# Dealing a state-space tile's TensorE work out over its steps, and ScalarE's carry copies first

## Chip, core and metric

One NeuronCore of a Trainium2 chip. The metric is the device time of one launch in microseconds; the kernel before takes 13555.56 us (median of 3 runs, 13552.48 to 13592.16).

## What is computed

Eight images of 64 x 64 tokens with 96 channels go through a group norm and a VMamba-like layer, then a linear attention and an 8-bit feed-forward layer. The work that the change touches is the selective scan of the first layer: four directions `k` over the 4096 tokens (row order, column order, and both reversed), 192 channels, 16 states each:

```
x_dbl = einsum('bkdl,kcd->bkcl', xs, x_proj_w)      # dts, Bs, Cs
delta = softplus(einsum(dts, dt_proj_w) + dt_proj_b)
step:  dA = exp(delta * A);  h = dA * h + (delta * u) * B;  y = sum_n h * C
out_y = y + xs * D            # the four directions are summed
```

## The kernel before

**Tiles and units.** An image's scan is 16 tiles: tile `s` is direction `k = s // 4`, a quarter of 1024 tokens. In directions 1 and 3 (tiles 4 to 7 and 12 to 15) the tokens are in column order, so an access pattern over `xa`, `xb`, `y0` or `y1` takes every 64th element; in the others it is contiguous. In a tile there are 24 units: units 0 to 15 are the 16 states of the first 128 channels (half 0), units 16 to 23 hold two states each of the last 64 channels (half 1). Fifteen tiles of an image have a successor in it, 120 in all.

**A unit's way through the engines.** TensorE spreads the unit's row of B over the partitions (`spread_b`, L567, two bf16 matmuls into a pair of PSUM banks), VectorE multiplies it by delta times x (`mult`, L1145), ScalarE computes the decay (L862, or L858 into PSUM), VectorE scans (L1163), GpSimd multiplies the state by C (`product`, L1359), and TensorE sums the products into y (`sum_y`, L592 in half 0, L594 in half 1; an f32 matmul shows as two records, one half of a unit). Every fourth unit (2, 6, 10, ...) has no spread and no `mult`: GpSimd makes its new state (L1369) from a B loaded by DMA, and its decay (L858) lies in the PSUM pair. Here "scan 8", "mult 8", "product 8" are the instructions of unit 8. VectorE's order in a group of four units from `a` is mult a, mult a+1, scan a, scan a+1, mult a+3, scan a+2, scan a+3.

**What sets the order.** Each engine's program is written out by hand over steps `v` = 0 to 23 of a tile; an engine runs its list in order and waits on semaphores. On TensorE step `v` issues the spread of a unit two or three ahead (for v mod 4 = 0, 2, 3; it waits for scan `v`, which frees the PSUM pair) and then the sums that lag four or five steps. Steps 0 and 1 carry three pieces (one 512-column half of a unit) each, step 2 one, step 3 three, step 4 none, then from step 5 on about one and three in turn, step 20 none. There are two banks for y (6, 7) and two (4, 5) that the projection and the delta product share.

**The next tile's preparation** is threaded through the current one: `project` (TensorE, L532 and L534, four f32 products) at step 4; `take_projection` (ScalarE, L819, L823) at 6; `rests` (GpSimd, L1331) after product 7; `middle` (ScalarE, L827, L828) at 8; `low` (VectorE, L1115, SBUF and SBUF to SBUF) after scan 11; `project_dt` of half 0 (TensorE, L548, L549) at 12, its softplus (ScalarE, L835, L837) at 14, `finish_delta` (VectorE, L1127) after mult 19; `project_dt` of half 1 at 18, its softplus at 19, its `finish_delta` after scan 23. SyncE's queue stores the projection to DRAM (after unit 12's load) and loads the C and B rows, 512 KB to a unit, waiting for `y_summed` and `scan_done`.

**The y of the other directions** (`earlier_y`, L577): before the first sum of each half, at steps 5 and 21, TensorE writes both banks from `y0` or `y1` (or from x times D in direction 0) with `start=True`; the sums then accumulate. It stands behind a wait for `y_taken`, ScalarE's copy of the half before (`take_y`, L877, at steps 4 and 20).

**ScalarE's carry copies** (`keep_states`, L869) save the last state of two units for the next tile; scan `u` + 4 waits for them, since four state buffers rotate. In an even step they come after that step's decays.

Of the kernel before, what the change touches and what calls it, by code (L numbers as in the profile page):

```python
# [34 lines left out]
P = 128  # L35
# [3 lines left out]
DH = D - P  # L39
# [8 lines left out]
U0, U1 = NS, NS // 2  # L48
U = U0 + U1
# [78 lines left out]
def bass_vmamba_attn_ffn(nc, x, out, w):  # L128
    with ExitStack() as ctx:
# [343 lines left out]
        def _(pe):  # L473
# [46 lines left out]
            group_stats(0)  # L520
            conv(0, range(16))

            def project(m, tile):

                if tile.s == 0:

                    pe.wait_ge(conv_act, m * PER["conv_act"] + 16)
                    pe.wait_ge(in_copied, m * PER["in_copied"] + 16)
                else:
                    pe.wait_ge(delta_ready, m * PER["delta_ready"] + tile.s * 2)  # L530
                for q in range(2):
                    pe.matmul(bank(MB + q), wx0[:, tile.k, :], tile_of(xa, slice(0, P), tile.k, tile.pos, q, 2),  # L532
                              start=True, stop=False)
                    mm = pe.matmul(bank(MB + q), wx1[:, tile.k, :],  # L534
                                   tile_of(xb, slice(0, DH), tile.k, tile.pos, q, 2), start=False, stop=True)
                mm.then_inc(proj_ready, 1)

            def project_dt(m, tile, half):


                if half == 0:
                    pe.wait_ge(stack_ready, m * PER["stack_ready"] + tile.s + 1)
                else:
                    pe.wait_ge(delta_ready, m * PER["delta_ready"] + tile.s * 2 + 1)
                rows, cols = slice(96, 96 + NDT), slice(half * P, (half + 1) * P)
                for q in range(2):
                    src = stack[rows, tile.s % 2, q * T:(q + 1) * T]
                    pe.matmul(bank(MB + q), wdt1[rows, tile.k, cols], src, start=True, stop=False)  # L548
                    mm = pe.matmul(bank(MB + q), wdt2[rows, tile.k, cols], src, start=False, stop=True)  # L549
                mm.then_inc(dt_ready, 1)  # L550


            project(0, start)
            project_dt(0, start, 0)
            project_dt(0, start, 1)

            def image(b, more):

# [12 lines left out]
                def earlier_y(tile, half):  # L571
# [4 lines left out]
                    for q in range(2):  # L576
                        pe.matmul(ps[rows, YB + q, :], w_, tile_of(buf, rows, tile.k, tile.pos, q, 2),  # L577
                                  start=True, stop=False)

                def sum_y(tile, u, parts):  # L580

                    half = half_of(u)
                    if u in (0, U0) and 0 in parts:
                        if tile.s * 2 + half > 0:
                            pe.wait_ge(y_taken, b * PER["y_taken"] + tile.s * 2 + half)
                        pe.sem_inc(passed, 1)
                        earlier_y(tile, half)
                    pe.wait_ge(p_done, b * PER["p_done"] + tile.s * U + u + 1)
                    for q in parts:
                        p = cp[:, u % CR, q * T:(q + 1) * T]  # L590
                        if half == 0:
                            m = pe.matmul(bank(YB + q), ident[:, :], p, start=False, stop=(u == U0 - 1))  # L592
                        else:
                            m = pe.matmul(ps[0:DH, YB + q, :], fold[:, :], p, start=False, stop=(u == U - 1))  # L594
                    if 1 in parts:
                        m.then_inc(y_summed, 1)

# [27 lines left out]
                spread_b(start, 1, None)  # L625
                for tile in tiles:
                    nxt = tiles[tile.s + 1] if tile.s + 1 < TILES else None
                    for v in range(U):
                        step(tile.s * U + v)
                        if nxt is not None:  # L630
                            if v == 4:
                                project(b, nxt)
                            if v == 12:
                                project_dt(b, nxt, 0)
                            if v == 18:
                                project_dt(b, nxt, 1)
                for v in range(UNITS, UNITS + 4):
                    step(v)


                pe.wait_ge(y_taken, b * PER["y_taken"] + 2 * TILES)
# [115 lines left out]
                                          start=(m_ == 0), stop=(m_ == HM - 1))  # L757
                    m.then_inc(f2_ready, 1)
                if more:
                    project(b + 1, start)  # L760
                    project_dt(b + 1, start, 0)
                    project_dt(b + 1, start, 1)

                    pe.wait_ge(f_rounded, b * PER["f_rounded"] + 8)

# [6 lines left out]
        def _(act):  # L772
# [73 lines left out]
            def image(b, more):  # L846
# [481 lines left out]
        def _(pool):  # L1328
# [22 lines left out]
            def image(b, more):  # L1351
# [20 lines left out]
                for tile in tiles:  # L1372
                    nxt = tiles[tile.s + 1] if tile.s + 1 < TILES else None
                    for v in range(U):
                        product(tile, v)
                        if nxt is not None:
                            if v == 7:
                                rests(b, nxt)
                            if v == 18:
                                delta_x(b, nxt, 0)  # L1380
                            if v == 23:
                                delta_x(b, nxt, 1)
                        t, u = unit(tile.s * U + v + 3)
                        if t is not None and is_p(u):
                            new_state(t, u)
# [109 lines left out]
```

## Time and profile before

| | |
|---|---|
| median of three runs | 13555.56 us |
| profiled execution | 13562.66 us |
| its span | 13560.5 us |
| mean granted TensorE clock | 0.869 |
| busy: VectorE, TensorE records, GpSimd, ScalarE | 85%, 82%, 74%, 41% |
| largest wait of VectorE | 826.7 us, before L1145, for L567 |

An engine's busy share is the time in which an instruction of it is recorded; matmul ends are modelled, so TensorE's is not its share at peak. "Granted clock" 1.00 is 2.4 GHz and 0.50 is 1.2 GHz. A record "x2" joins two instructions that follow one another, and its time is that of both.

### The profile page before, as it was taken

How to read it: one execution, taken by the hardware profiler on the slowest of the kernel's cores; microseconds unless marked ns; L12 is line 12 of the kernel's file. 1: busy time of each engine (PE TensorE's matmuls, PEld its weight loads, DVE VectorE, ACT ScalarE, POOL GpSimd, SP SyncE). 2: the span in 40 equal slices, each digit the busy share in tenths (PEclk: the TensorE clock that was granted, in tenths of full speed). 3: DMA queues.
4: the chain of work that ended last, by engine and by line, in shares of the span. 5: the costliest groups of instructions: out<-in, count | busy, mean ns of one | idle time of the engine just before them, and what ended most of it. 6: DMA issues, size and time to landing. Idle time of an engine off the chain costs nothing.

```text
span 13560.5 us, 105836 instructions
## 1 busy us (share of the span) xinstructions
PE 11123.4 (82%) x26416; PEld 4046.0 (30%) x26416; DVE 11462.3 (85%) x7614; ACT 5595.9 (41%) x6947; POOL 10054.9 (74%) x4420
## 2 busy tenths in 40 slices
PE   6888888888788887888878888788887888878887
PEld 2222332223322233222332223322232222422223
DVE  7898788987889878898788987889878898788986
ACT  3444344443444434444344443444434444344443
POOL 4888558885588855888558885688846888478884
PEclk8888888888888888898888888889888898888887
DMA  3555436554355543565436653456534565345652
GB/s 108 179 179 175 133 104 180 179 177 125 108 178 180 177 123 111 177 183 174 120 117 183 178 179 109 126 178 186 174 101 136 177 181 176 96 145 178 181 176 84
DMA packets 587163, 2078.44 MB, mean 153 GB/s; under 512 B 86860, under 2 KB 87404, under 8 KB 583334
## 3 DMA queue, kind: packets, MB, share of 16 engines
q1 hardware_dynamic: 586502, 2071.12, 50.5%
q8 instruction: 233, 3.82, 0.1%
q14 instruction: 428, 3.51, 0.1%
HBM read 2041.42 MB, written 29.36 MB: 153 GB/s over the span
## 4 chain that ended last, share of the span: by engine, by line
PE 38%; DVE 28%; issue 26%; ACT 6%; DVEq 1%; POOL 1%; DMA 0%; SPq 0%; ACTq 0%; POOLq 0%
DVE work L1163 17%; PE ps L592 10%; DVE ps L1145 5%; PE ps L577 4%; PE ps L567 4%; PE ps L594 4%; ACT ps L858 3%; PE ps L534 3%; PE ps L532 3%; DVE ps L1105 2%; PE ps L677 1%; PE ps L676 1%; PE ps L548 1%; ACT y L877 1%; PE ps L661 1%
## 5 line engine op out<-in xcount | busy, mean ns | idle before, releaser
L1359 POOL TENSOR_TENSOR work<-work 128x1024 f32<-128x1024 f32 x3072 | 7268.4, 2386 | 1349.2 <-DVE work L1163 1320.6
L592 PE MATMUL ps<-work,ident 128*128 128x512 f32 x8192 | 4287.4, 658 | 0.0
L1163 DVE TENSOR_TENSOR_SCAN work<-work,carry,ps 128x1024 f32<-128x1024 f32 x1728 | 3975.2, 2328 | 2.8
L1145 DVE TENSOR_TENSOR ps<-both,ps 128x1024 f32<-128x1024 f32 x2304 | 2765.5, 1216 | 843.8 <-PE ps L567 826.7
L567 PE MATMUL ps<-stack,sel_b 96*128 96x512 bf16 x4608 | 1548.2, 421 | 1956.3 <-DVE work L1163 1922.0
L862 ACT ACTIVATE work<-both,a_neg 128x1024 f32<-128x1024 f32 x2304 | 2604.9, 1144 | 504.1 <-DVE work L1163 478.4
L858 ACT ACTIVATE ps<-both,a_neg 128x1024 f32<-128x1024 f32 x768 | 857.9, 1117 | 3772.6 <-DVE work L1163 3772.3
L592 PEld LDWEIGHTS ps<-work,ident 128*128 128x128 f32 x8192 | 1737.9, 213 | 1797.8 <-issue 1550.1
L594 PE MATMUL ps<-work,fold 128*64 128x512 f32 x4096 | 2044.2, 636 | 0.0
L1369 POOL TENSOR_TENSOR work<-both,work 128x1024 f32<-128x1024 f32 x768 | 1803.5, 2348 | 6.1 <-POOL both L1342 3.3
L1163 DVE TENSOR_TENSOR_SCAN work<-ps,carry,work 128x1024 f32<-128x1024 f32 x576 | 1353.0, 2349 | 176.1 <-ACT carry L869 120.0
L567 PEld LDWEIGHTS ps<-stack,sel_b 96*128 96x128 bf16 x4608 | 314.1, 100 | 3846.1 <-DVE work L1163 3341.7
L1395 POOL CAST work<-work 128x512 fp8e5<-128x512 f16 x192 | 116.7, 645 | 1722.6 <-DVE work L1296 1718.5
L1163 DVE TENSOR_TENSOR_SCAN work<-work,ps 128x1024 f32<-128x1024 f32 x576 | 1289.7, 2266 | 1.0
L877 ACT COPY y<-ps 128x1024 f32<-128x1024 f32 (+1 forms) x256 | 375.4, 1466 | 1297.2 <-PE ps L594 866.7
L594 PEld LDWEIGHTS ps<-work,fold 128*64 128x64 f32 x4096 | 526.1, 143 | 1264.8 <-issue 1063.1
L577 PE MATMUL ps<-y,ident 128*128 128x512 f32 (+1 forms) x768 | 608.1, 923 | 129.6 <-ACT y L877 129.6
L835 ACT ACTIVATE dt<-ps 128x1024 f32<-128x1024 f32 x256 | 261.0, 1020 | 765.7 <-PE ps L549 765.7
L1105 DVE SCALAR_TENSOR_TENSOR ps<-work,taps,ps 128x504 f32<-128x504 f32 (+2 forms) x640 | 462.7, 725 | 116.0 <-PE ps L516 52.8
L1331 POOL TENSOR_TENSOR dt<-proj,stack 108x1024 f32<-108x1024 f32 x128 | 272.8, 2132 | 322.8 <-ACT stack L823 322.4
L1163 DVE TENSOR_TENSOR_SCAN work<-ps,work 128x1024 f32<-128x1024 f32 x192 | 439.4, 2289 | 76.2 <-ACT carry L869 42.6
L511 PE MATMUL ps<-padded,wconv 96*128 96x512 f32 x1024 | 491.4, 625 | 1.4 <-ACT xb L805 1.4
(155 smaller groups left out, 8378.3 us busy)
## 6 DMA issues: line engine op xcount, KB each, us to landing
work<-bc SPq DMA_DIRECT2D x2560, 512.0 KB, 4.2
work<-bc SPq DMA_DIRECT2D x2560, 256.0 KB, 5.7
bc<-proj SPq DMA_DIRECT2D x128, 128.0 KB, 4.6
both<-in_x SPq DMA_DIRECT2D x8, 1536.0 KB, 9.6
work<-in_x SPq DMA_DIRECT2D x8, 1536.0 KB, 6.4
out<-y SPq DMA_DIRECT2D x8, 1536.0 KB, 5.1
y<-in_conv_w SPq DMA_DIRECT2D x1, 864.0 KB
sel_b<-in_sel_b SPq DMA_DIRECT2D x1, 576.0 KB
```

Of the source, the lines that this page charges most:

```text
L567: m = pe.matmul(bank(2 * x_pair(u) + q), sel_b[:, u, :], stack[0:96, tile.s % 2, q * T:(q + 1) * T], start=True, stop=True)
L577: pe.matmul(ps[rows, YB + q, :], w_, tile_of(buf, rows, tile.k, tile.pos, q, 2), start=True, stop=False)
L592: m = pe.matmul(bank(YB + q), ident[:, :], p, start=False, stop=(u == U0 - 1))
L594: m = pe.matmul(ps[0:DH, YB + q, :], fold[:, :], p, start=False, stop=(u == U - 1))
L858: act.activation(pair(2 * x_pair(u)), src, ACT.Exp, scale=scale).then_inc(dp_ready, 1)
L862: act.activation(da[:, v_index(u) % DR, :], src, ACT.Exp, scale=scale).then_inc(da_ready, 1)
L877: act.copy(tile_of(y1 if half else y0, rows, tile.k, tile.pos), shaped(pair(YB, DH if half else P), tile.k)).then_inc(y_taken, 1)
L1105: dve.scalar_tensor_tensor(out=dst, in0=src, scalar=taps[:, t, tap:tap + 1], in1=dst, op0=ALU.mult, op1=ALU.add).then_inc(conv_tap, 1)
L1145: dve.tensor_tensor(x_, du[:, half_of(u), :], x_, ALU.mult).then_inc(mult_done, 1)
L1163: dve.tensor_tensor_scan(scan_order(h[:, u % HR, :], tile.k), scan_order(decay, tile.k), scan_order(new, tile.k), 0.0 if tile.first else c ...
L1359: pool.tensor_tensor(c_, h[:, u % HR, :], c_, ALU.mult).then_inc(p_done, 1)
L1369: pool.tensor_tensor(x_, du[:, half_of(u), :], x_, ALU.mult).then_inc(xp_ready, 1)
```

## The change

On TensorE the four projection products are issued at steps 0, 2 and 4 (one, one, two), the delta product of half 0 at steps 12 and 13, that of half 1 at step 20, and the earlier y piece by piece at steps 8 and 10 (half 0), 22 and the next tile's 1 (half 1), accumulating into banks that the first sum has started. ScalarE copies the carries ahead of a step's decays, and its `middle` and second softplus stand one and three steps later. GpSimd's `rests` stands behind product 8.

```diff
-                for q in range(2):
-                    pe.matmul(bank(MB + q), wx0[:, tile.k, :], tile_of(xa, slice(0, P), tile.k, tile.pos, q, 2),
-                              start=True, stop=False)
-                    mm = pe.matmul(bank(MB + q), wx1[:, tile.k, :],
-                                   tile_of(xb, slice(0, DH), tile.k, tile.pos, q, 2), start=False, stop=True)
-                mm.then_inc(proj_ready, 1)
+                for piece in pieces:
+                    q = piece // 2
+                    if piece % 2 == 0:
+                        pe.matmul(bank(MB + q), wx0[:, tile.k, :],
+                                  tile_of(xa, slice(0, P), tile.k, tile.pos, q, 2), start=True, stop=False)
+                    else:
+                        mm = pe.matmul(bank(MB + q), wx1[:, tile.k, :],
+                                       tile_of(xb, slice(0, DH), tile.k, tile.pos, q, 2), start=False, stop=True)
+                if 3 in pieces:
+                    mm.then_inc(proj_ready, 1)
...
-                    for q in range(2):
-                        pe.matmul(ps[rows, YB + q, :], w_, tile_of(buf, rows, tile.k, tile.pos, q, 2),
-                                  start=True, stop=False)
+                    pe.matmul(ps[rows, YB + q, :], w_, tile_of(buf, rows, tile.k, tile.pos, q, 2),
+                              start=False, stop=False)
...
-                        pe.sem_inc(passed, 1)
-                        earlier_y(tile, half)
...
-                            m = pe.matmul(bank(YB + q), ident[:, :], p, start=False, stop=(u == U0 - 1))
+                            m = pe.matmul(bank(YB + q), ident[:, :], p, start=(u == 0), stop=(u == U0 - 1))
...
                     for v in range(U):
                         step(tile.s * U + v)
+                        if prv is not None and v == 1:
+                            earlier_y(prv, 1, 1)
                         if nxt is not None:
+                            if v in (0, 2):
+                                project(b, nxt, (v // 2,))
                             if v == 4:
-                                project(b, nxt)
-                            if v == 12:
-                                project_dt(b, nxt, 0)
-                            if v == 18:
-                                project_dt(b, nxt, 1)
+                                project(b, nxt, (2, 3))
+                            if v in (12, 13):
+                                project_dt(b, nxt, 0, (v - 12,))
+                            if v == 20:
+                                project_dt(b, nxt, 1, range(2))
+                        if v in (8, 10):
+                            earlier_y(tile, 0, (v - 8) // 2)
+                        if v == 22:
+                            earlier_y(tile, 1, 0)
...
-                        decays(tile.s * U + v + 2)
                         if v % 2 == 0:
                             t, u = unit(tile.s * U + v - 2)
                             if t is not None:
                                 keep_states(t, u)
+                        decays(tile.s * U + v + 2)
...
-                            if v == 8:
+                            if v == 9:
                                 middle(b, nxt)
                             if v == 14:
                                 softplus(b, nxt, 0)
-                            if v == 19:
+                            if v == 22:
                                 softplus(b, nxt, 1)
...
                         if nxt is not None:
-                            if v == 7:
+                            if v == 8:
                                 rests(b, nxt)
```

## Rows read from the trace of the kernel before

**Rows 1.** The page, busy us (share of the span) and instructions of each engine
```profile
PE 11123.4 (82%) x26416; PEld 4046.0 (30%) x26416; DVE 11462.3 (85%) x7614; ACT 5595.9 (41%) x6947; POOL 10054.9 (74%) x4420
```

**Rows 2.** Waits of VectorE: us in total, times, longest us
```profile
DVE ps L1145 <- PE ps L567: 826.7, 394, 6.8
...
DVE work L1163 <- ACT carry L869: 162.6, 467, 2.4
...
DVE work L1163 <- ACT ps L858: 50.4, 73, 2.0
```

**Rows 3.** Timeline, mult 8: start, us, instruction [idle before <-releaser]
```profile
203.87 1.23 DVE L1145 TENSOR_TENSOR ps<-both,ps 128x1024 f32<-128x1024 f32 x1 [6.52 <-PE ps L567]
...
13218.55 2.52 DVE L1145 TENSOR_TENSOR ps<-both,ps 128x1024 f32<-128x1024 f32 x2 [5.99 <-PE ps L567]
```

**Rows 4.** Timeline, TensorE in a tile in column order
```profile
5601.23 1.88 PE L532 MATMUL ps<-xa,wx 128*128 128x512 f32 x2
...
5608.94 3.78 PE L577 MATMUL ps<-y,ident 128*128 128x512 f32 x4
```

**Rows 5.** Windows: us, PE, PEld, DVE, ACT, POOL busy, granted clock, DMA, GB/s
```profile
5601.30:5604.60 3.30, 3.30 (x5) 0.42 (x3) 3.06 (x3) 2.45 (x4) 3.30 (x2) 1.00 0.78 293
5604.70:5611.40 6.70, 6.70 (x8) 2.14 (x8) 4.04 (x2) 2.81 (x5) 5.96 (x4) 0.50 0.03 10
...
5234.90:5263.30 28.40, 15.34 (x21) 3.87 (x20) 24.62 (x14) 12.10 (x15) 23.88 (x12) 0.50 0.06 20
```

**Rows 6.** Timeline, start of a tile in row order that begins at 6027.88
```profile
6033.08 5.36 PE L594 MATMUL ps<-work,fold 128*64 128x512 f32 x12
...
6038.49 0.61 PE L567 MATMUL ps<-stack,sel_b 96*128 96x512 bf16 x2
...
6040.59 2.33 DVE L1145 TENSOR_TENSOR ps<-both,ps 128x1024 f32<-128x1024 f32 x2
...
6045.67 1.02 PE L532 MATMUL ps<-xa,wx 128*128 128x512 f32 x2
...
6049.78 1.98 PE L577 MATMUL ps<-y,ident 128*128 128x512 f32 x4
```

**Rows 7.** Timeline, mult 21, first and last of the launch
```profile
248.73 1.23 DVE L1145 TENSOR_TENSOR ps<-both,ps 128x1024 f32<-128x1024 f32 x1 [1.06 <-PE ps L567]
...
13262.64 1.23 DVE L1145 TENSOR_TENSOR ps<-both,ps 128x1024 f32<-128x1024 f32 x1 [2.14 <-PE ps L567]
```

**Rows 8.** L1115: ns min/median/max; then its group, busy us, mean ns, idle
```profile
L1115 DVE TENSOR_TENSOR stack<-dt,stack x128: 1222/1310/6149, 160.5 to 13231.6; 38x1024 bf16<-38x1024 f32 x128
...
L1115 DVE TENSOR_TENSOR stack<-dt,stack 38x1024 bf16<-38x1024 f32 x128 | 291.8, 2279 | 110.7 <-ACT stack L828 107.0
```

**Rows 9.** Timeline, a long L1115 and GpSimd around it
```profile
6064.87 2.36 POOL L1359 TENSOR_TENSOR work<-work 128x1024 f32<-128x1024 f32 x1
6066.95 5.97 DVE L1115 TENSOR_TENSOR stack<-dt,stack 38x1024 bf16<-38x1024 f32 x1
...
6067.18 2.35 POOL L1359 TENSOR_TENSOR work<-work 128x1024 f32<-128x1024 f32 x1
...
6069.49 2.34 POOL L1369 TENSOR_TENSOR work<-both,work 128x1024 f32<-128x1024 f32 x1
```

**Rows 10.** Timeline, a short L1115, in a tile in column order
```profile
5716.37 5.66 POOL L1359 TENSOR_TENSOR work<-work 128x1024 f32<-128x1024 f32 x2 [1.29 <-DVE work L1163]
...
5718.56 1.25 DVE L1115 TENSOR_TENSOR stack<-dt,stack 38x1024 bf16<-38x1024 f32 x1
```

**Rows 11.** Timeline, GpSimd's rests
```profile
6055.84 2.14 POOL L1331 TENSOR_TENSOR dt<-proj,stack 108x1024 f32<-108x1024 f32 x1
```

**Rows 12.** Timeline, mult 16 in the tile of rows 9
```profile
6087.49 2.52 DVE L1145 TENSOR_TENSOR ps<-both,ps 128x1024 f32<-128x1024 f32 x2 [1.62 <-PE ps L567]
```

**Rows 13.** Timeline, VectorE in an image's last tile, which copies no carries
```profile
6580.20 4.58 DVE L1163 TENSOR_TENSOR_SCAN work<-work,carry,ps 128x1024 f32<-128x1024 f32 x2
...
6586.06 2.35 DVE L1163 TENSOR_TENSOR_SCAN work<-ps,carry,work 128x1024 f32<-128x1024 f32 x1 [0.15 <-ACT ps L858]
```

More of the change, by code:

```diff
@@ L521, in _, with project @@
             conv(0, range(16))
-            def project(m, tile):
-                if tile.s == 0:
+            def project(m, tile, pieces):
+                if 0 not in pieces:
+                    pass
+                elif tile.s == 0:
                     pe.wait_ge(conv_act, m * PER["conv_act"] + 16)
@@ L530, in project, with project_dt @@
                     pe.wait_ge(delta_ready, m * PER["delta_ready"] + tile.s * 2)
-                for q in range(2):
-                    pe.matmul(bank(MB + q), wx0[:, tile.k, :], tile_of(xa, slice(0, P), tile.k, tile.pos, q, 2),
-                              start=True, stop=False)
-                    mm = pe.matmul(bank(MB + q), wx1[:, tile.k, :],
-                                   tile_of(xb, slice(0, DH), tile.k, tile.pos, q, 2), start=False, stop=True)
-                mm.then_inc(proj_ready, 1)
-            def project_dt(m, tile, half):
-                if half == 0:
+                for piece in pieces:
[8 more added lines that the diff above has]
+                    mm.then_inc(proj_ready, 1)
+            def project_dt(m, tile, half, parts):
+                if 0 not in parts:
+                    pass
+                elif half == 0:
                     pe.wait_ge(stack_ready, m * PER["stack_ready"] + tile.s + 1)
@@ L545, in project_dt @@
                 rows, cols = slice(96, 96 + NDT), slice(half * P, (half + 1) * P)
-                for q in range(2):
+                for q in parts:
                     src = stack[rows, tile.s % 2, q * T:(q + 1) * T]
@@ L549, in project_dt @@
                     mm = pe.matmul(bank(MB + q), wdt2[rows, tile.k, cols], src, start=False, stop=True)
[L550 to L555, printed above, removed]
+                if 1 in parts:
+                    mm.then_inc(dt_ready, 1)
+            project(0, start, range(4))
+            project_dt(0, start, 0, range(2))
+            project_dt(0, start, 1, range(2))
             def image(b, more):
@@ L569, in spread_b, with earlier_y @@
                     m.then_inc(b_ready, 1)
-                def earlier_y(tile, half):
+                def earlier_y(tile, half, q):
                     rows = slice(0, DH) if half else slice(0, P)
@@ L575, in earlier_y @@
                                else (y1 if half else y0, ident[rows, rows]))
-                    for q in range(2):
-                        pe.matmul(ps[rows, YB + q, :], w_, tile_of(buf, rows, tile.k, tile.pos, q, 2),
-                                  start=True, stop=False)
+                    pe.matmul(ps[rows, YB + q, :], w_, tile_of(buf, rows, tile.k, tile.pos, q, 2),
+                              start=False, stop=False)
                 def sum_y(tile, u, parts):
@@ L591, in sum_y @@
                         if half == 0:
-                            m = pe.matmul(bank(YB + q), ident[:, :], p, start=False, stop=(u == U0 - 1))
+                            m = pe.matmul(bank(YB + q), ident[:, :], p, start=(u == 0), stop=(u == U0 - 1))
                         else:
-                            m = pe.matmul(ps[0:DH, YB + q, :], fold[:, :], p, start=False, stop=(u == U - 1))
+                            m = pe.matmul(ps[0:DH, YB + q, :], fold[:, :], p, start=(u == U0), stop=(u == U - 1))
                     if 1 in parts:
@@ L627, in image @@
                     nxt = tiles[tile.s + 1] if tile.s + 1 < TILES else None
+                    prv = tiles[tile.s - 1] if tile.s else None
                     for v in range(U):
                         step(tile.s * U + v)
+                        if prv is not None and v == 1:
+                            earlier_y(prv, 1, 1)
                         if nxt is not None:
+                            if v in (0, 2):
+                                project(b, nxt, (v // 2,))
                             if v == 4:
-                                project(b, nxt)
-                            if v == 12:
-                                project_dt(b, nxt, 0)
-                            if v == 18:
-                                project_dt(b, nxt, 1)
+                                project(b, nxt, (2, 3))
[7 more added lines that the diff above has]
+                            earlier_y(tile, 1, 0)
                 for v in range(UNITS, UNITS + 4):
                     step(v)
+                    if v == UNITS + 1:
+                        earlier_y(tiles[-1], 1, 1)
                 pe.wait_ge(y_taken, b * PER["y_taken"] + 2 * TILES)
@@ L759, in image @@
                 if more:
-                    project(b + 1, start)
-                    project_dt(b + 1, start, 0)
-                    project_dt(b + 1, start, 1)
+                    project(b + 1, start, range(4))
+                    project_dt(b + 1, start, 0, range(2))
+                    project_dt(b + 1, start, 1, range(2))
                     pe.wait_ge(f_rounded, b * PER["f_rounded"] + 8)
```

## The prediction

> **What bounds the kernel now.** I read the busy times first [rows 1]: VectorE is busy 85% of the span, GpSimd 74%, TensorE's records 82%, and none is full. What VectorE does in its idle time is in its waits [rows 2]: inside the scan loop it waits 826.7 us for TensorE's spread of B (line 567) before a multiply, and 162.6 + 50.4 us for ScalarE (carry copy, decay) before a scan. Over 120 tiles that is some 8.5 us of a tile of about 89. A pair of scans or multiplies follows at 2.26 and 1.13 a piece [rows 6, 13], so 24 scans, 18 multiplies, two L1127 and one short L1115 make a floor of 78.
>
> Where the 826.7 us fall is read from VectorE's timeline. Calling the multiply of unit u "mult u": mult 8 waits in each of the 120 tiles that have a successor, 490 us together (first and last of them in [rows 3]): about 6.2 where the next tile is in column order (8 tiles of an image) or the tile is the first of an image, 2.4 once, 0.6 in the others. TensorE is then still in the projection (step 4) and the "earlier y" of step 5, in front of the spread for unit 8. Mult 21 waits 120 times, 235 us together (first and last in [rows 7]): the delta product of step 18 (L548, L549) stands before the spread for unit 21. The remaining 102 us are 58 before mult 16, the rest at a tile's first multiplies.
>
> Two things set what those TensorE pieces cost. One projection piece (one f32 product, two records) takes 1.03 us in row order (four pieces from 6045.67 to 6049.78) [rows 6], and 1.9 to 2.0 in column order, at a granted clock of 1.00, the 2.4 GHz level [rows 4, 5]; one earlier-y piece 0.9 against 1.85 (L577 x4 is two of them, 1.98 and 3.78 with the last record's drain) [rows 4, 6]. And in an image's first 28 us the clock is 0.50 throughout (1.2 GHz) after TensorE had mostly waited [rows 5].
>
> There is a second cost inside VectorE's busy time. L1115 ("low") takes 1.22 to 6.15 us, 291.8 together [rows 8]. It is the only instruction of the scan loop with two inputs in SBUF. In 27 of the 120 tiles it takes about 6.0: it starts at 6066.95 while GpSimd's product 10 still runs to 6067.23, and then waits through product 11 and the new state after it, two more instructions, until GpSimd has nothing left to start [rows 9]. Where product 10 ended up to 0.25 us after low's start it went first and took 1.25 to 1.4 (product 11 then takes 3.3) [rows 10]; where it ended later, it lost every time in the looped images. So the loser is decided by whether GpSimd's next instruction is already waiting when the port comes free.
>
> **The change, part by part.**
> (a) Mult 8. Step 4 keeps two of four projection pieces, step 5 loses its earlier y. Column order: spread 7, 3.9 of projection and 1.7 of sums fit into the 5.7 us from scan 4's end to scan 6's. The wait goes. What is late next is the sum of unit 0 if the clock falls to 0.50 behind the column-order pieces, as it does at 5604.7 now [rows 5]: 3.4 us in place of 1.7, about 2.4 at mults 8 and 9; I charge half of it in 64 tiles, 77, and 3.5 in each first tile, 28. Bounds 0 and 180. Term: -490 + 105 = -385.
> (b) Mult 21. The delta product goes to step 20, where no sum is due and the next spread is two scans off. Log of half 1 moves to ScalarE's step 22; its end falls 11.5 us after scan 19, the L1127 that needs it is due 12.6 after: hidden with 1.1 to spare. Term -235 (bounds -235 and -180).
> (c) Carry copies first. They no longer stand between the decay and the third scan of each group of four, whose wait shrinks from 0.24 to what a tile without copies shows, 0.15 [rows 13]. 768 such scans at 0.15 are 115 against 213: -98. If the wait of scan 22 stays (ScalarE's take of y in step 20 sits before it), -50.
> (d) The tile's start. From scan 0's end TensorE has now spread 3 and six sum pieces, L594 x12, 5.36 us, and is done 0.05 us before scan 2 ends (6033.08 to 6038.49) [rows 6]; mult 4 can spare 1.5 us more, mult 5, whose spread waits for scan 3, only 0.4. Here the change puts a projection piece into step 0, an earlier-y piece into step 1 and a projection piece into step 2. Row order: 1.03 + 0.9 shifts spread 4 by 1.9, mult 4 by 0.25; then 0.9 of sum and 1.05 of projection stand before spread 5, mult 5 waits 1.3. Together 1.55. Column order both: 1.95 + 1.85 shift spread 4 by 3.6, mult 4 waits 2.1, and 0.9 + 1.95 before spread 5 make 2.2: 4.3. An image has 4 tiles of 1.55, 4 mixed ones of 3.35, 4 of 4.3, 2 of 2.45, and 0.95 in the first and last: 42.6. Term: +340 for 8 images. Lower bound +150 (row-order prices everywhere), upper +420 (clock at 0.50).
> (e) Rests. GpSimd's L1331, 2.1 us [rows 11], goes from behind product 7 to behind product 8, ScalarE's casts of it one step later. Now product 7, rests and a new state run in the time in which VectorE waits for mult 8, and GpSimd stands idle 1.29 us before product 10 in the column-order tiles [rows 10]. Afterwards, from scan 8's end: products 8, 9, 10 at 2.33 and rests at 2.1 are 9.1 us; VectorE's scan 9, mult 11, wait 0.15, scans 10 and 11 are 2.26 + 1.13 + 0.15 + 4.53 = 8.1. So product 10 ends 1.0 to 1.1 us after low starts, in every tile, whatever waited before mult 8, and product 11 is ready behind it. By rows 9 low then waits through product 10's last 1.1, product 11 (2.31), the new state (2.35), and takes 1.09 itself: 6.85 us. 120 x 6.85 = 822 against 282 now (291.8 less the eight starts of images at 1.22): +540. The other end is that low gets the port when product 10 ends: 2.2 us, 120 x 2.2 = 264, -18. I take the first: those 27 tiles have exactly this state, and none in it went the other way. The Trainium skill, page "SBUF — State Buffer", section "Who interferes with whom", says that a VectorE instruction with two SBUF inputs contends with a GpSimd one that reads SBUF, which the trace agrees with (5.97 against 1.25), and that issue order decides who blocks; by that rule low, issued ahead of product 11, would be next. Rows 9 speak against it; it is the first rival below.
> (f) Mult 16. After a long low TensorE comes back late and slow to its sums, and mult 16 waits 1.62 [rows 12]. Splitting the delta product of half 0 over steps 12 and 13 leaves the same work before the spread for unit 16. 120 x 1.6 = 192 against 58: +134; with a short low 0.
> No instruction is added or dropped; DMA issues keep their places and their semaphores; the projection's wait, now in step 0, is for a VectorE result of the tile before.
>
> **Sum.** -385 - 235 - 98 + 340 + 540 + 134 = +296. The profiled execution took 13562.7 (span 13560.5), 7 above the median of the three runs: 13859 for a profiled one, 13852 against the median. I forecast 13850, +2.2%.
>
> **Rivals.**
> A, faster: low goes next once product 10 ends. (e) becomes -18, (f) 0: the sum is -385 - 235 - 98 + 340 - 18 = -396, 13160. It decides at the port alone: below about 4.4 us for low on average the change pays. For it: low has been waiting longest. Against: rows 9.
> B, a mixture: in the 64 column-order tiles stalls between scans 8 and 11 of over 0.9 us (a slow clock before spread 11) bring product 10's end inside 0.26 us, as now. Each such tile saves 5.6 + 1.6 less the stall, 6.1: -390, so -94 in all, 13460. For it: the clock does fall there now. Against: what falls before scan 8 doesn't help, since rests follow product 8.
> C, no difference: half of (d) is absorbed by waits that exist (-170) and scan 22 and mult 16 come out better (-120): 13560.
> D, worse: (d) at 0.50 clock and 2.4 at mults 8 and 9 everywhere: 14000.
>
> **Numbers.** Forecast 0.55 (its own range 13650 to 13950), A 0.20, B 0.12, C 0.08, D 0.05. Faster by over 0.3% (what a measurement here can tell from nothing): A, most of B, a sliver of C, 0.32; within it 0.08; slower 0.60. The range reaches into A because it is the largest other case: 13100 to 13950.
>
> **What would show it.** (a), (b): no wait for L567 before mults 8 and 21, total well under 826.7. (c): ScalarE waits before scans near 115. (d): waits before mults 4 and 5, 1.5 in row order, over 4 in column order. (e): L1115 at a median near 6.85, group near 830 us; at 2.2 rival A holds. (f): 1.6 before mult 16. The forecast is wrong if L1115's group stays under 500 us.

## Result and profile after

The changed kernel takes 14013.33 us (median of 4 runs, 14011.81 to 14018.74) against 13565.38 beside it: ratio 1.0328, 95% interval 1.0310 to 1.0346. It is slower, as forecast, but by 3.3% where 2.2% was forecast, and it lies 63 us above the top of the range.

VectorE's busy time rose from 11462.3 [rows 1] to 12031.8 us, while nothing was added to it. Of these 569.5 us, 543.4 are `low`. The page after (busy us, share, instructions), its group of L1162 (`mult`, L1145 before) and of L1132 (`low`, L1115 before), and `low` in the view of one line (ns min/median/max):

```profile
PE 11226.4 (80%) x26416; PEld 3965.1 (28%) x26416; DVE 12031.8 (86%) x7614; ACT 5583.3 (40%) x6947; POOL 9970.1 (71%) x4420
...
L1162 DVE TENSOR_TENSOR ps<-both,ps 128x1024 f32<-128x1024 f32 x2304 | 2784.6, 1218 | 786.9 <-PE ps L576 766.2 <-POOL both L1359 5.1
...
L1132 DVE TENSOR_TENSOR stack<-dt,stack 38x1024 bf16<-38x1024 f32 x128 | 835.2, 6525 | 110.7 <-ACT stack L845 106.9
...
L1132 DVE TENSOR_TENSOR stack<-dt,stack x128: 1222/6838/7417, 161.1 to 13633.3; 38x1024 bf16<-38x1024 f32 x128
...
DVE ps L1162 <- PE ps L576: 766.2, 542, 3.8
...
DVE work L1180 <- ACT carry L886: 90.7, 296, 1.6
...
DVE work L1180 <- ACT ps L875: 39.6, 170, 1.1
```

`low` went from 291.8 to 835.2 us, and its median from 1.31 to 6.84 [rows 8]. The wait for TensorE before multiplies fell only from 826.7 [rows 2] to 766.2: it moved. A timeline of one row-order tile after (it begins at 6201.89) shows where to. Its start (columns as in rows 6):

```profile
6200.92 1.97 PE L585 MATMUL ps<-y,ident 64*64 64x512 f32 x2
...
6202.82 1.03 PE L576 MATMUL ps<-stack,sel_b 96*128 96x512 bf16 x2
...
6203.78 4.08 PE L600 MATMUL ps<-work,fold 128*64 128x512 f32 x6
6203.89 1.23 DVE L1162 TENSOR_TENSOR ps<-both,ps 128x1024 f32<-128x1024 f32 x1 [0.77 <-PE ps L576]
...
6211.05 1.12 PE L536 MATMUL ps<-xa,wx 128*128 128x512 f32 x2
...
6216.47 1.23 DVE L1162 TENSOR_TENSOR ps<-both,ps 128x1024 f32<-128x1024 f32 x1 [0.91 <-PE ps L576]
...
6243.55 6.73 DVE L1132 TENSOR_TENSOR stack<-dt,stack 38x1024 bf16<-38x1024 f32 x1
...
6246.85 2.35 POOL L1386 TENSOR_TENSOR work<-both,work 128x1024 f32<-128x1024 f32 x1
...
6255.11 1.03 PE L576 MATMUL ps<-stack,sel_b 96*128 96x512 bf16 x2 [8.35 <-DVE work L1180]
...
6255.94 5.27 PE L598 MATMUL ps<-work,ident 128*128 128x512 f32 x6
...
6265.62 2.52 DVE L1162 TENSOR_TENSOR ps<-both,ps 128x1024 f32<-128x1024 f32 x2 [2.38 <-PE ps L576]
```

The earlier-y piece of step 22 (L585, 1.97 us) ends behind scan 23, so the spread of unit 1 is late, and mult 1 waits 0.77. Six sum records take 4.08 and 5.27 us where six take 2.74 at a granted clock of 1.00. In windows over the first and over the second (columns as in rows 5):

```profile
6202.80:6207.80 5.00, 5.00 (x10) 1.18 (x9) 4.23 (x4) 0.00 (x0) 5.00 (x3) 0.64 0.20 73
6255.94:6261.20 5.26, 5.26 (x8) 1.74 (x7) 5.02 (x4) 2.28 (x3) 3.97 (x3) 0.52 0.06 26
```

I summed VectorE's idle time ahead of each position of the tile over the launch, before and after, against the prediction's terms. Of the 451.6 us between the spans (13560.5 and 14012.1), the scan phases hold +420.1, the tail behind the last scan +44.3, and the stretches between images -13.4.

| term | forecast | measured | from |
|---|---|---|---|
| (a) mult 8 | -385 | -470 | 489.7 to 19.7 |
| (b) mult 21 | -235 | -221 | 234.6 to 13.5 |
| (c) waits of scans | -98 | -91 | 256.1 to 164.9 |
| (d) mults 0, 1, 4, 5 | +340 | +475 | 47.4 to 522.6 |
| (e) `low`, 120 tiles | +540 | +543 | 282.0 to 825.4 |
| (f) mult 16 | +134 | +152 | 58.0 to 210.1 |
| end of the scans, last image | none | +44 | 206.7 to 251.0 |

Terms (a) to (f) add up to +388. The other 32 of the scan phases' 420 lie in small differences between neighbouring records and have no term. The last line is no wait of VectorE in a tile. Behind the last scan TensorE idles 1.95 us for ScalarE's last y, before and after. First before, then after:

```profile
13367.42 1.13 PE L644 MATMUL ps<-y,ones_d 128*128 128x512 f32 x2 [1.95 <-ACT y L877]
...
13367.40:13527.40 160.00, 124.97 (x427) 75.77 (x428) 75.38 (x94) 48.08 (x79) 0.00 (x0) 0.70 0.02 9
```

```profile
13773.66 2.01 PE L661 MATMUL ps<-y,ones_d 128*128 128x512 f32 x2 [1.95 <-ACT y L894]
...
13773.70:13933.70 160.00, 144.01 (x256) 60.06 (x257) 52.15 (x67) 35.23 (x56) 0.00 (x0) 0.50 0.02 9
```

The same idle time ends at a clock of 1.00 before (1.13 us for two records) and at 0.50 after, and there it stays for 160 us, though TensorE is busy 90% of them. In the other seven images of the profiled execution of after it stayed up.

### The profile page after: what moved, and what is told of

It reads as the page before. It is cut to its first block, busy times and chain, and to the rows that moved or that the text cites. A ratio compares the mean times of both kernels' runs of the same rounds, so it can differ in the third digit from the quotient of the medians.

```text
span 14012.1 us, 105828 instructions
## 1 busy us (share of the span) xinstructions
PE 11226.4 (80%) x26416; PEld 3965.1 (28%) x26416; DVE 12031.8 (86%) x7614; ACT 5583.3 (40%) x6947; POOL 9970.1 (71%) x4420
## 4 chain that ended last, share of the span: by engine, by line
PE 38%; issue 26%; DVE 25%; ACT 5%; POOL 4%; DVEq 1%; DMA 0%; SPq 0%; POOLq 0%; ACTq 0%
DVE work L1180 16%; PE ps L600 10%; PE ps L598 8%; PE ps L576 5%; DVE ps L1162 4%; POOL work L1376 3%; ACT ps L875 3%; PE ps L585 3%; DVE ps L1122 2%; PE ps L539 1%; PE ps L536 1%; PE ps L694 1%; PE ps L693 1%; PE ps L678 1%; DVE stack L1132 1%
## 5 line engine op out<-in xcount | busy, mean ns | idle before, releaser
L1376 POOL TENSOR_TENSOR work<-work 128x1024 f32<-128x1024 f32 x3072 | 7179.1, 2359 | 1854.7 <-DVE work L1180 1796.4
L576 PE MATMUL ps<-stack,sel_b 96*128 96x512 bf16 x4608 | 1602.1, 434 | 2451.0 <-DVE work L1180 2418.6
L1162 DVE TENSOR_TENSOR ps<-both,ps 128x1024 f32<-128x1024 f32 x2304 | 2784.6, 1218 | 786.9 <-PE ps L576 766.2
L600 PE MATMUL ps<-work,fold 128*64 128x512 f32 x4096 | 2151.4, 658 | 10.2 <-ACT y L894 9.0
L1132 DVE TENSOR_TENSOR stack<-dt,stack 38x1024 bf16<-38x1024 f32 x128 | 835.2, 6525 | 110.7 <-ACT stack L845 106.9
L585 PE MATMUL ps<-y,ident 128*128 128x512 f32 (+1 forms) x768 | 646.0, 929 | 0.0
```

Of the source, the lines that this page charges most:

```text
L576: m = pe.matmul(bank(2 * x_pair(u) + q), sel_b[:, u, :], stack[0:96, tile.s % 2, q * T:(q + 1) * T], start=True, stop=True)
L600: m = pe.matmul(ps[0:DH, YB + q, :], fold[:, :], p, start=(u == U0), stop=(u == U - 1))
L1132: dve.tensor_tensor(stack[rows, tile.s % 2, :], rest[rows, :], stack[rows, tile.s % 2, :], ALU.subtract).then_inc(stack_ready, 1)
L1162: dve.tensor_tensor(x_, du[:, half_of(u), :], x_, ALU.mult).then_inc(mult_done, 1)
L1376: pool.tensor_tensor(c_, h[:, u % HR, :], c_, ALU.mult).then_inc(p_done, 1)
```

## Experiments

Ratios are against the kernel before, run beside on the same chip, with their 95% intervals. "Scan phases" is the sum over the images from the first multiply to the last scan: 11229.0 us before, 11649.1 after.

### Is it where the rests stand?

The changed kernel with the rests and `middle` one step earlier again:

```diff
-                            if v == 8:
+                            if v == 7:
                                 rests(b, nxt)
...
-                            if v == 9:
+                            if v == 8:
                                 middle(b, nxt)
```

> The changed kernel with GpSimd's rests back behind product 7 and ScalarE's middle back in step 8. Theory 'no stall left': what makes low lose the port is that GpSimd has 13.8 us of work from scan 7's end to product 10's end (four products... product 7, rests, a new state, products 8, 9, 10) against 12.9 us on VectorE once mult 8 no longer waits, wherever rests stands; low stays near 6.6 us in nearly all tiles and the time within 0.5% of the changed kernel (about 13980). Rival 'place of rests': low is back at 1.3 us in most tiles and the time falls to about 13320.

Measured: 14217.84 us, 1.0500 (1.0471 to 1.0529). The scan phases fell by 104 us, but the group of `low` is still 738.7 us, mean 5771 ns: long in 103 of the 120 tiles, short in 17. The total missed the 0.5% expected, and that is the clock behind the scans: it was down behind all eight images' scans (behind one in the changed kernel), and the stretches between images grew by 320 us. So the rests' place is not by itself what costs `low` its port.

The other way round, the kernel before with that edit alone:

```diff
-                            if v == 7:
+                            if v == 8:
                                 rests(b, nxt)
...
-                            if v == 8:
+                            if v == 9:
                                 middle(b, nxt)
```

> The kernel before with only rests behind product 8 and middle in step 9. Theory: from scan 8's end GpSimd has 9.1 us to product 10's end against 8.1 on VectorE whatever mult 8 waited, so low takes about 6.85 us in all 120 tiles (group near 830 us), mult 16 waits 1.6 more in 90 of them, and the time goes up by 543 + about 100 to some 14200. Rival 'it needs mult 8's wait gone too': low stays as it was, 13565.

Measured: 14241.09 us, 1.0527 (1.0501 to 1.0552). One line of its trace:

```profile
L1115 DVE TENSOR_TENSOR stack<-dt,stack x128: 1221/6632/7151, 160.3 to 13903.0; 38x1024 bf16<-38x1024 f32 x128
```

Mult 8 and mult 21 wait as before, and `low` is long in the tiles all the same (group 812.4 us). The scan phases are 687 us above the kernel before, 521 of them `low` and 100 the wait of mult 16. Together: the rests behind product 8 without the rest of the change, or the rest of the change without them, each makes `low` long in most or all tiles.

The records of the kernel before say what was different there. In its 93 short tiles product 10 ended 0.16 to 0.32 us after `low` began; in all 120 tiles of the changed kernel it is 0.93 to 1.72 us. GpSimd had not run dry in these 93: product 11 followed product 10 without idle time, `low` went first and product 11 took the longer time [rows 10]. So a ready instruction of GpSimd is not enough to hold `low` back; it also lost only where product 10 kept it waiting for longer (the border is at 0.26 us in images 0 to 6, between 0.32 and 0.36 in the last). Why it lies there, no run shows.

### Who gets the port?

The changed kernel, GpSimd made to wait for `low` ahead of product 11:

```diff
                     for v in range(U):
+                        if nxt is not None and v == 11:
+                            pool.wait_ge(stack_ready, b * PER["stack_ready"] + nxt.s + 1)
+                            pool.sem_inc(passed, 1)
                         product(tile, v)
```

> The changed kernel, in which GpSimd's product 11 waits until low has written its result, so that nothing of GpSimd's is ready when product 10 frees the port. Theory 'the port goes to GpSimd as long as its next instruction is ready': low takes about 2.2 us (1.1 until product 10 ends, 1.09 itself), its group is near 275 us in place of 835, the waits before mult 16 fall from 210 to under 60, and the scan stages together from 11649 to about 10880; the launch 13250, or 13560 if the clock falls at the ends of the scans. Rival 'low is slow by itself when GpSimd has been busy': it stays near 6.9.

Measured: 13401.68 us, 0.9898 (0.9878 to 0.9919). The line of `low`, and one of its tiles:

```profile
L1132 DVE TENSOR_TENSOR stack<-dt,stack x128: 1222/2243/2806, 159.6 to 13057.2; 38x1024 bf16<-38x1024 f32 x128
...
5978.25 4.67 POOL L1376 TENSOR_TENSOR work<-work 128x1024 f32<-128x1024 f32 x2
...
5981.89 2.11 DVE L1132 TENSOR_TENSOR stack<-dt,stack 38x1024 bf16<-38x1024 f32 x1
...
5984.26 2.35 POOL L1376 TENSOR_TENSOR work<-work 128x1024 f32<-128x1024 f32 x1 [1.34 <-DVE stack L1132]
...
5988.83 0.74 PE L576 MATMUL ps<-stack,sel_b 96*128 96x512 bf16 x2 [3.73 <-DVE work L1180]
...
5989.36 4.35 PE L598 MATMUL ps<-work,ident 128*128 128x512 f32 x6
...
5998.12 2.52 DVE L1162 TENSOR_TENSOR ps<-both,ps 128x1024 f32<-128x1024 f32 x2 [1.16 <-PE ps L576]
```

`low` starts at 5981.89, product 10 ends at 5982.92, `low` 1.08 later: 2.11 in place of 6.73, with the same instruction at the same moment (product 10 ends 0.94 to 1.72 us after the start of `low`, as in the changed kernel). Only whether GpSimd's next instruction was ready differs. This is the price that rival A had for `low`, and the scan phases fell by 582 us. Mult 16 did not follow: it still waits 183.1 us, where I expected under 60. That is the larger part of what the scan phases missed (11067.5 for 10880) and with them the launch (13250, with the clock up behind the scans, as it was). The rows show why: TensorE idles 3.73 us for scan 12 and then runs six sums in 4.35.

`low` moved to GpSimd itself, behind product 11 (VectorE's call of it goes):

```diff
-                        if nxt is not None and a == 8:
-                            low(b, nxt)
...
+            def low(m, tile):
+                pool.wait_ge(p_done, m * PER["p_done"] + (tile.s - 1) * U + 12)
+                pool.wait_ge(mid_ready, m * PER["mid_ready"] + tile.s * 2 + 2)
+                rows = slice(64, 96 + R)
+                pool.tensor_tensor(stack[rows, tile.s % 2, :], rest[rows, :], stack[rows, tile.s % 2, :],
+                                   ALU.subtract).then_inc(stack_ready, 1)
+                pool.wait_ge(stack_ready, m * PER["stack_ready"] + tile.s + 1)
...
                                 rests(b, nxt)
+                            if v == 11:
+                                low(b, nxt)
```

> The changed kernel with low (the subtraction of L1132) moved from VectorE to GpSimd, behind product 11. Theory: the 825 us of low and the 150 us before mult 16 go, GpSimd has 2.1 us more a tile, which its idle time takes: 13050 to 13150, faster than both kernels. Rival 'GpSimd is the next bound': it has 79 us of work a tile and its lag at product 12 (3.4 us) shows as waits of scans and multiplies for it, 13300 or more.

Measured: 13291.11 us, 0.9822 (0.9781 to 0.9864). On GpSimd the instruction takes 2.12 us in every tile:

```profile
L1348 POOL TENSOR_TENSOR stack<-dt,stack x120: 2119/2124/2131, 214.2 to 12941.6; 38x1024 bf16<-38x1024 f32 x120
```

The scan phases are 10623.9 us, 1025 below after, 605 below before. TensorE's longest idle time between scan 11 and scan 14 is 1.15 us on average, six sums take 2.74 in every tile, and mult 16 waits 0.0. The total missed its 13150 because the clock fell behind the scans in seven images (between images 308 us more than in the kernel before).

### The idle 1.95 us behind the scans

The previous kernel (`low` on GpSimd), with the first six of the products that follow (they need half 0 alone) issued ahead of the wait for the last y:

```diff
-                pe.wait_ge(y_taken, b * PER["y_taken"] + 2 * TILES)
+                pe.wait_ge(y_taken, b * PER["y_taken"] + 2 * TILES - 1)
+                pe.wait_ge(scan_done, b * PER["scan_done"] + UNITS)
+                for c in range(6):
+                    cols = slice(c * T, (c + 1) * T)
+                    pe.matmul(bank(c), ones_d[:, :], y0[:, cols], start=True, stop=False)
+                pe.wait_ge(y_taken, b * PER["y_taken"] + 2 * TILES)
```

> The kernel of x3_low_pool, and TensorE issues six of the layer norm's first sums over y0 before it waits for the last copy of y, so that it has work in the 2 us in which it stood idle at the end of an image's scan. Theory 'the clock falls in that gap': in x3_low_pool the granted clock fell to 0.50 within 1 us of the end of seven images' scans and stayed there for 99 us of dense work, 44 us of an image; without the gap it stays at 1.00, the time between the scans falls by some 310 us to about 1940 in all, and the launch to about 12970. Rival 'the clock there goes by the scan stage before it': the clock falls as before, 13260 to 13290.

Measured: 12924.55 us, 0.9541 (0.9525 to 0.9557); its four runs lie between 12917.99 and 12930.55, those without the filling between 13228.07 and 13318.31. 345.7 of the 346.3 us between the two spans came from the stretches between images; the scan phases differ by 2.7. The end of image 3's scans, with the 99 us that follow, without the filling:

```profile
6469.67 1.50 PE L661 MATMUL ps<-y,ones_d 128*128 128x512 f32 x2 [1.95 <-ACT y L894]
...
L667 PE MATMUL ps<-xa,ones_d 128*128 128x512 f32 x16 | 16.6, 1141 | 0.0
...
6469.70:6568.70 99.00, 98.23 (x112) 25.37 (x113) 35.41 (x52) 31.50 (x57) 0.00 (x0) 0.50 0.07 30
```

and with it:

```profile
6318.00 5.42 PE L662 MATMUL ps<-y,ones_d 128*128 128x512 f32 x12
...
L673 PE MATMUL ps<-xa,ones_d 128*128 128x512 f32 x16 | 9.0, 644 | 0.0
...
6317.00:6416.00 99.00, 95.85 (x259) 49.73 (x257) 48.60 (x73) 42.21 (x86) 0.00 (x0) 0.79 0.08 32
```

The same sixteen records took 1141 ns each at 0.50 and 644 with the gap filled. In 99 us TensorE ran 112 records in the one and 259 in the other, about half of them already of the next, smaller products (96 columns). A busy share of 99% at half the clock is less work than 97% above it. The clock is not at 1.00 for good with the gap filled either: the window's mean is 0.79.

### The tile's start

The changed kernel with the four projection pieces together in step 4 and the earlier y of half 1 in steps 21 and 23:

```diff
-                        if prv is not None and v == 1:
-                            earlier_y(prv, 1, 1)
...
-                            if v in (0, 2):
-                                project(b, nxt, (v // 2,))
                             if v == 4:
-                                project(b, nxt, (2, 3))
+                                project(b, nxt, range(4))
...
-                        if v == 22:
-                            earlier_y(tile, 1, 0)
+                        if v in (21, 23):
+                            earlier_y(tile, 1, (v - 21) // 2)
...
-                    if v == UNITS + 1:
-                        earlier_y(tiles[-1], 1, 1)
```

> The changed kernel with the pieces at a tile's start taken away: the four projection pieces in step 4, the earlier y of half 1 in steps 21 and 23. Theory: the waits of mults 1, 4 and 5 (about 490 us after) go, 180 to 250 come back before mult 8 in the 64 tiles whose successor is in column order, low stays at 825: about 13745. Rival 'the start costs nothing by itself' (TensorE's lateness there is the slow clock of the tile's end): unchanged, 14010.

Measured: 14127.11 us, 1.0444 (1.0419 to 1.0469). The scan phases fell by 193 us: the waits of mults 1 and 4 are gone and 17.9 is left of mult 5's, but mult 8 has 285.1 again and mult 16 has 262. The clock behind the scans fell in every image and took 304 us back.

Only the earlier y of half 1 put back, the projection left where the change has it:

```diff
-                        if prv is not None and v == 1:
-                            earlier_y(prv, 1, 1)
...
-                        if v == 22:
-                            earlier_y(tile, 1, 0)
+                        if v in (21, 23):
+                            earlier_y(tile, 1, (v - 21) // 2)
...
-                    if v == UNITS + 1:
-                        earlier_y(tiles[-1], 1, 1)
```

> The changed kernel with one part of the tile-start edits undone: the earlier y of half 1 goes back to steps 21 and 23, the projection pieces stay in steps 0, 2 and 4. If the terms at the tile's start add up piece by piece as in the prediction: the wait of mult 1 goes (59 to under 15 us), that of mult 4 falls from 233 to 30 to 90 us (the projection piece of step 0 alone, 1.03 or 1.95 us against 1.5 us of slack), that of mult 5 stays at 120 to 200. Scan phases together fall by 170 to 280 us. Rival: a late start of the sums at a slow clock sets these waits, whatever pieces are there; then all three stay within 20% of 59, 233 and 215. The end of an image's scan now has no piece in front of TensorE's idle stretch: if that stretch decides the clock of what follows, up to 44 us an image come on top, some 300 in all.

Measured: 13937.85 us, 1.0268 (1.0236 to 1.0299), with single runs from 13857.65 to 14020.24. Mult 1 waits 0.0, mult 4 52.0, mult 5 204.4 (just above the 200 expected), and the scan phases fell by 253 us. So of the 475 us of term (d) the earlier-y pieces make about half and the projection pieces the other half, almost all of that before mult 5. In the profiled execution (the longest of the four) the clock fell behind the scans in seven of eight images, +261 us between images, which takes back the whole gain. A spread of 163 us among four runs is what some four images at about 44 us would make, and the mean clocks go with it (0.861 in the longest run, 0.866, 0.867, 0.872 in the shortest); that is an inference, as only one run has a trace. This kernel has no earlier-y piece ahead of TensorE's idle 1.95 us, and the clock fell there all the same.

### The carry copies

```diff
-                        if v % 2 == 0:
-                            t, u = unit(tile.s * U + v - 2)
-                            if t is not None:
-                                keep_states(t, u)
                         decays(tile.s * U + v + 2)
+                        if v % 2 == 0:
+                            t, u = unit(tile.s * U + v - 2)
+                            if t is not None:
+                                keep_states(t, u)
```

> The changed kernel with one edit undone: ScalarE's copies of the carry states stand behind the decays of their step again. Theory of the prediction's term (c), copies first shorten the third scan of each group: undoing it gives back about 91 us of scan waits, near 14100. Rival, from the two traces: the third scans still wait 0.24 us in the tiles that have copies, and what shrank was the wait of scan 22, which follows from the softplus of half 1 moved to step 22; then the 24 x 8 x 16 scans wait as before within 10 us together and the time stays within 20 us of 14013.

Measured: 13975.57 us, 1.0315 (1.0297 to 1.0332), runs from 13972.73 to 14016.72. The scan phases are 11655.4 against 11649.1, all scans' waits 172.3 against 164.9. The waits only change their name:

```profile
DVE work L1180 <- ACT carry L886: 136.7, 460, 1.6
...
DVE work L1180 <- ACT ps L875: 14.8, 69, 1.0
```

136.7 + 14.8 = 151.5 here against 90.7 + 39.6 = 130.3 in the changed kernel. The edit is worth about 7 us, not 98; the third scans wait 0.24 us in the median with it and without it. The total missed the 20 us expected: the profiled execution (14016.72) is the longest of the four, and its clock fell behind one image's scans; the other three are some 40 us shorter and have no trace. Scan 22 waits 54.1 here, 56.5 after and 138.5 before: that gain doesn't come from the copies. What else moved on ScalarE is the softplus of half 1, from step 19 to 22; it was not undone by itself, so that this is the cause of scan 22's gain is not shown.

### All that helped, together

`low` on GpSimd, the gap filled, the projection's pieces in steps 3, 4, 4 and 5, the earlier y of half 1 in steps 21 and 23, as above:

```diff
-                            if v in (0, 2):
-                                project(b, nxt, (v // 2,))
-                            if v == 4:
-                                project(b, nxt, (2, 3))
+                            if v in (3, 4, 5):
+                                project(b, nxt, ((0,), (1, 2), (3,))[v - 3])
```

> x5_low_pool_fill with the start of a tile freed: the projection's pieces in steps 3, 4, 4 and 5, the earlier y of half 1 in steps 21 and 23. Theory: the 500 us before mults 1, 4 and 5 go, up to 0.8 us comes back before mult 8 in the 64 tiles with a successor in column order: scan stages 10624 to about 10200, the launch 12550 to 12650. Rival 'GpSimd binds': its 79 us of work a tile holds the stages at 10400 or more and its products show as what scans wait for.

Measured: 12531.43 us (12529.74 to 12532.63), 0.9249 (0.9234 to 0.9265), below the range expected and 7.5% faster than before. Scan phases 10243.7 us, mean clock 0.916, and what is left in VectorE's waits:

```profile
DVE ps L1162 <- PE ps L576: 209.7, 193, 3.1
DVE work L1180 <- ACT carry L886: 85.8, 246, 2.5
DVE work L1180 <- POOL work L1392: 62.1, 77, 1.9
```

The same with GpSimd waiting for VectorE's `low` in place of doing it:

> x7_yield (low on VectorE, product 11 behind it) with the same filled gap and the same freed start as x6_low_pool_fill_start. Theory: 2.2 us a tile on VectorE in place of 2.1 on GpSimd: scan stages about 10450, the launch about 12800, 200 behind x6_low_pool_fill_start. Rival 'GpSimd binds': this one is the faster of the two.

Measured: 12964.47 us, 0.9569 (0.9553 to 0.9585), short of the expected 12800. `low` is short (277.9 us in the tiles), mult 8 waits 172.8 and mult 16 still 152.5. Moving the instruction is worth 433 us more than making its rival wait. The scan phases differ by 437: 278 is `low` itself, now off VectorE, and 152.5 is the wait of mult 16, which the other kernel doesn't have.

## Why the prediction missed

The direction, the term that decides it and its price held; the size missed, by 155 us of the profiled execution (13859 against 14014.0).

- **(e), the port**: +543 against +540. Product 10 ended 0.93 to 1.72 us after the start of `low` in the tiles, and the median is 6.84 against 6.85. GpSimd's wait (`low` 2.24) shows that product 11, ready behind product 10, is what costs it. The prediction's wording, that the loser goes by whether GpSimd's next instruction is already waiting, is not the whole of it: in the 93 short tiles before, product 11 followed without idle time, and `low` still went first. By the Trainium skill, page "SBUF — State Buffer", section "Who interferes with whom", issue order decides who blocks. Those 93 tiles agree (`low` began 0.12 to 0.28 us ahead of product 11 and went first); the changed kernel's 120 disagree, in the form that was rival A: `low` began 1.1 us ahead of product 11 in the median and still finished 5.7 behind product 10. The rival had 0.20. Rival B, with `low` short in the column-order tiles, didn't come either: no tile is short.
- **(d), the tile's start: the step that failed.** +475 against +340, above its upper bound of 420. Mult 5 came as worked out: 1.36 us with row order on both sides and 2.20 with column order, against 1.3 and 2.2. Two things were mis-sized. The piece of step 22 was not followed to the spread of unit 1: 45 us before mult 1 that the sum lacks. And mult 4 has 233 us where the sum has some 130: 1.53 against 0.25 in the tiles with row order on both sides, 2.44 against 2.1 with column order. I priced the row-order tiles at 1.00, while from mult 0 to mult 4 the mean clock is 0.84 in them, against 0.98 in the same tiles before; the tile above shows 4.08 for six records. Putting the earlier y back took away mult 1's whole wait and some 180 of mult 4's 233.
- **The end of the scans: a term that was missing.** +44 in one image. The sum has no term for it. TensorE's idle 1.95 us is the same before and after; the clock that came out of it was not.
- **(a)**: -470 against -385. The 105 us charged for slow sums at mults 8 and 9 didn't come. With (d) this partly cancels: the sum of these terms looks better than its parts. Rival D, 14000 at 0.05, comes within 14 us of the time by the same luck: its (d) at the low clock came, its 2.4 us at mults 8 and 9 didn't, and among others the 32 of small differences and the 44 of the last image's end, which it doesn't have, stand in their place.
- **(b)**: -221 against -235; 13.5 are left.
- **(c)**: -91 against -98 in total, by another mechanism. The copies ahead of the decays leave the third scans' 0.24 as it is in the median, and undoing them costs 7. The tiles at 0.15 [rows 13] have no wait for a copy at all; I read their shorter wait as one without a copy in ScalarE's way. The gain is scan 22's (138.5 to 56.5), whose wait I had only in a clause as one that might stay.
- **(f)**: +152 against +134. TensorE does come back late and slow, but "with a short low 0" is wrong: 183.1 and 152.5 with `low` at 2.2 us. After idle times of TensorE of mostly 2.9 to 4.1 us the six sums that follow took about 4.4 in these two. Over the 120 tiles of after, mult 16's wait and the time of these six go together at a correlation of 0.98.

What stays open: why the clock falls behind the same 1.95 us in some images and executions, and in none of the eight of the profiled execution before. In the profiled executions without the fill it fell at none of eight image ends in three kernels (before; before with the rests moved; GpSimd waiting for `low`), at one in two (after; the copies put back), at seven in two (`low` on GpSimd; earlier y put back) and at all eight in two (rests put back; the whole tile start put back). Kernels with an earlier-y piece shortly ahead of the gap are on both sides, and so are those without. With the gap filled it fell there at none of the 24 image ends of the three profiled executions; what ahead of the gap decides was not found. Nor was it found why `low` goes first when its wait for product 10 is short.

## What to carry over

Before moving work, look for short instructions whose duration has two values in the trace: `low` at 1.25 or 6 was a warning that a shift of under a microsecond would tip it, and each of two harmless-looking edits did. In this kernel such an instruction was best moved to the engine it competes with. Where TensorE idles ahead of a long dense stretch, fill the gap with whatever is ready, and price every matmul that follows an idle time at both clock levels.

## What the runs showed of the hardware

GpSimd kept the port from VectorE across up to two whole further instructions (6.84 us median against 2.24 once the next one had to wait), where VectorE's instruction had begun 0.93 to 1.72 us before the running one ended; where it had begun only 0.16 to 0.25 us before, it went first in every such tile (1.24 to 1.34), ahead of a product that followed without idle time. A clock that fell to 0.50 within 1 us of a gap of 1.95 us stayed there through 99 us (160 in the last image) of f32 matmuls with TensorE busy 99% (90%) of the time, 44 us an image. Within one execution it fell behind some images' scans and not behind others, and one kernel's runs went from 13857.65 us at a mean clock of 0.872 to 14020.24 at 0.861.
